# First weight loads as f32 with casts on ScalarE and VectorE, Q three tiles behind K, and the first FFN block's front between the last Q groups

**Profile.** One profiled execution on the slowest core, in us unless ns is written; L12 is line 12 of the kernel. 1 busy time (PEld: TensorE's weight loads), 2 busy tenths in 40 slices (PEclk: granted clock), 3 DMA queues, 4 the chain that ended last, 5 costly groups with the idle time before them and its releaser, 6 DMA issues.

```text
span 3027.8 us, 48784 instructions; the slowest of 8 cores (3013.3 to 3027.8 us)
## 1 busy us (share of the span) xinstructions
PE 2893.1 (96%) x18638; PEld 1782.6 (59%) x18962; DVE 2042.9 (67%) x2745; ACT 1730.2 (57%) x2715; POOL 444.1 (15%) x1047
## 2 busy tenths in 40 slices
PE   2999889999969999999999999999999999999998
PEld 1544444444436666666666666666666666666665
DVE  4644334343247888887778888877787878777886
ACT  0222222223247777777676777676767667777766
POOL 0111111001001111111111111121111111211111
PEclk8999999999989999999999999999999999999999
DMA  9238962222144455454444555444455555454544
GB/s 212 60 89 153 158 110 75 91 63 90 34 141 155 157 176 184 161 188 161 160 161 164 176 176 188 161 160 161 161 173 179 183 170 166 153 162 166 172 158 151
DMA packets 156981, 451.24 MB, mean 149 GB/s; under 512 B 15516, under 2 KB 48412, under 8 KB 155218
## 3 DMA queue, kind: packets, MB, share of 16 engines
q1 hardware_dynamic: 148258, 425.04, 43.6%
q0 software_dynamic: 8496, 23.07, 5.8%
HBM read 412.40 MB, written 67.11 MB: 158 GB/s over the span
## 4 chain that ended last, share of the span: by engine, by line
PE 93%; DMA 4%; issue 1%; another core or an unknown queue 1%; DVE 1%; ACT 0%; POOL 0%; SPq 0%; POOLq 0%; ACTq 0%; DVEq 0%
PE bk L697 29%; PE bk L759 29%; PE bk L621 7%; PE bk L383 7%; PE bk L396 7%; PE bk L365 7%; DMA wv<-wv_t 2%; DMA mscr<-mst 1%; PE bk L583 1%; DMA qscr<-qst 1%; PE bk L617 1%; PE bk L679 1%; PE bk L415 1%; PE bk L754 1%; PE bk L599 1%
## 5 line engine op out<-in xcount | busy, mean ns | idle before, releaser
L697 PE MATMUL bk<-xnF,w 128*128 128x256 bf16 x8192 | 938.6, 273 | 1.0 <-DVE xnF L686 1.0
L759 PE MATMUL bk<-w2r,yb 128*128 128x512 bf16 x3904 | 901.0, 379 | 13.3 <-issue 4.7
L697 PEld LDWEIGHTS bk<-xnF,w 128*128 128x128 bf16 x8192 | 801.4, 98 | 135.7 <-issue 1.6
L710 ACT ACTIVATE kbuf<-bk,b1s 128x256 int32<-128x256 f32 x1024 | 428.2, 470 | 556.2 <-PE bk L697 554.7
L759 PEld LDWEIGHTS bk<-w2r,yb 128*128 128x128 bf16 x4096 | 397.0, 98 | 447.8 <-issue 6.5
L732 DVE TENSOR_TENSOR y1b<-y1b,y0b 128x1024 f32<-128x1024 f32 x256 | 313.1, 1223 | 344.1 <-ACT y1b L723 343.2
L740 DVE SCALAR_TENSOR_TENSOR jbi<-jbi,y0b 128x1024 f32<-128x1024 f32 x256 | 312.4, 1220 | 3.4
L736 DVE TENSOR_TENSOR jbi<-jbi,y1b 128x1024 f32<-128x1024 int32 x256 | 311.9, 1218 | 0.0
L716 ACT ACTIVATE segb<-kbuf,cst 128x1024 int32<-128x1024 int32 x256 | 294.3, 1150 | 8.6 <-ACT kbuf L710 0.3
L388 ACT CAST vt<-bk 128x512 bf16<-128x512 f32 x128 | 75.0, 586 | 379.2 <-PE bk L383 379.2
L723 ACT ACTIVATE y1b<-segb,cst 128x1024 f32<-128x1024 int32 x256 | 290.2, 1133 | 0.0
(11 more groups left out here) (116 smaller groups left out, 2418.0 us busy)
## 6 DMA issues: line engine op xcount, KB each, us to landing
w2r<-w2scr SPq DMA_DIRECT2D x512, 512.0 KB, 4.8
xr<-xin SPq DMA_DIRECT2D x128, 512.0 KB, 7.6
yout<-rr SPq DMA_DIRECT2D x64, 512.0 KB, 3.1
qscr<-qst SPq DMA_DIRECT2D x128, 128.0 KB, 1.9
qf<-qscr SPq DMA_DIRECT2D x32, 512.0 KB, 6.4
w<-w_d POOLq DMA_DIRECT2D x8, 1024.0 KB, 12.0
mscr<-mst SPq DMA_DIRECT2D x32, 256.0 KB, 2.0
w2scr<-w_d POOLq DMA_DIRECT2D x8, 1024.0 KB, 21.2
```

The lines of the kernel that those rows point to most:

```text
L697: tt = p.T(lambda e, d=d, fc=fc, sub=sub: e.matmul(HB[a][:, sub * 256:sub * 256 + 256], lhsT=w1[:, d * FF + fc * 128:d * FF + fc * 128 + 1 ...
L710: t_k[(g, a)] = p.S(lambda s, sub=sub, fc=fc, o=o: s.activation(out=kbuf[g % 2][:, o:o + 256], in_=HB[a][:, sub * 256:sub * 256 + 256], fu ...
L759: tt = p.T(lambda e, f=f, pr=pr, n=n, s2=s2, hf=hf: e.matmul(ACC[n], lhsT=yb[q % 3][:, f * 256 + s2 * 128:f * 256 + s2 * 128 + 128], rhs=w ...
```

**Timings so far.**

| what | value |
|---|---|
| time, median of 3 runs | 3026.29 us (3025.9 to 3101.34) |
| profiled execution, its own time | 3029.61 us |
| its span, slowest core (all cores 3013.3 to 3027.8) | 3027.8 us |
| busy TensorE / VectorE / ScalarE | 2893.1 / 2042.9 / 1730.2 us |
| TensorE busy, 0 to 83.14 us, granted clock | 24.73 us, 0.88 |
| TensorE busy, 200 to 830 us, granted clock | 610.91 of 630 us, 0.99 |
| TensorE busy, 830 to 894 us, granted clock | 34.94 of 64 us, 0.79 |
| TensorE busy, 894 to 2980 us, granted clock | 2069.75 of 2086 us, 1.00 |

**Task.**

```python
x = x + layernorm(attn(layernorm(x)))      # x: 32 x 2048 x 1024, f32
x = x + layernorm(ffn(layernorm(x)))

def attn(x):                               # 16 heads of 64, kernel features
    Q, K, V = heads(x @ W.T + b)           # three weights, 1024 x 1024
    Qf = relu(Q * norm @ P.T) + 1e-6
    Kf = relu(K * norm @ P.T) + 1e-6
    KV, Ksum = Kf.T @ V, Kf.sum(rows)      # over the whole sequence
    return (Qf @ KV) / (Qf @ Ksum + EPS) @ Wo.T + bo

def ffn(x):                                # 1024 -> 4096 -> 1024
    h = fix8(x @ w1 + b1)                  # fix8: round to multiples of 2**-8
    h = fix8(piecewise_linear_gelu(h))
    return fix8(h @ w2 + b2)
```

**Change tried.** Wk, Wv and Wq come as f32 on SyncE's queue, in quarters and in the order in which TensorE uses them; VectorE and ScalarE cast each quarter to bf16, half each. The fold takes its two halves of the rows one after the other. Constants that are not used at once (`bvb`, the bias rows, Wo) come later, bk comes as 128 x 8 and is spread on the chip. K, V of tiles 0 to 3 run before the Q fold; Q follows K by three tiles. The last six Q chunks stand between the steps of the first block's front; its first reads (`load_q(0)`, `load_m(0)`) are issued in the last tile, and the KV-times-Wo chunks of the last sequence rotate over six buffers instead of two.

```diff
-        mst = [sb(f"mst{i}", 192.5 + 2 * i, D, BF16) for i in range(2)]
+        mst = [sb(f"mst{i}", k, D, BF16) for i, k in enumerate((192.5, 194.5, 136, 138, 140, 142))]
...
-        for t in range(4):
-            t_x[t] = p.dma("Y", f"x{t % 4}", xr[t], xtile[t])
-        for out, src in ((bkx, bkx_d), (bqn, bq_d), (msk3[64:67, 0:2], msk3_d), (bo3[64:67], bo3_d),
...
-        t_wk = p.dma("G", "gk", seg3(stk, 8), rows(wk_n))
-        t_wv = p.dma("G", "gv", seg3(wv, 8), rows(wv_t))
-        t_wq = p.dma("G", "gq", seg3(stq, 8), rows(wq_n))
+        def load_w(name, k, dst, src, *w):
+            return p.dma("Y", f"{name}{k}", seg3(dst, 8)[:, 2 * k:2 * k + 2, :],
+                         rows(src)[:, 2 * k:2 * k + 2, :], *w)
+
+        def cast_w(k, dst, src, t_src):
+            a, b = (slice((2 * k + i) * D, (2 * k + i + 1) * D) for i in range(2))
+            return [p.V(lambda v: v.tensor_copy(out=dst[:, a], in_=src[:, a]), t_src),
+                    p.S(lambda s: s.copy(out=dst[:, b], in_=src[:, b]), t_src)]
+
+        for out, src in ((pbf, pbd_d), (idb, idb_d), (bqn, bq_d), (bkn, bk_d)):
+            t_c0 = p.dma("Y", "c0", out, src)
+        t_x[0] = p.dma("Y", "x0", xr[0], xtile[0])
+        t_wk = [load_w("lk", k, wkf, wk_n) for k in range(4)]
+        t_x[1] = p.dma("Y", "x1", xr[1], xtile[1])
+        t_wv = [load_w("lv", k, wvf, wv_t) for k in range(4)]
+        for t in range(2, 4):
+            t_x[t] = p.dma("Y", f"x{t}", xr[t], xtile[t])
...
+        ln_aggr(0, *ln_stats(0))
+        ln_apply(0)
+        t_wkc = cast_w(0, stk, wkf, t_wk[0])
+        t_wkc += cast_w(1, stk, wkf, t_wk[1])
+        ln_transpose(0, None)
+        ln_evac(0)
+        t_wkc += cast_w(2, stk, wkf, t_wk[2])
+        fold("k", 0, stk, wkp, (0, 1, 2, 3), t_wkc, "SV")
+        t_wkc += cast_w(3, stk, wkf, t_wk[3])
+        t_fk = fold("k", 1, stk, wkp, (0, 1, 2, 3), t_wkc, "SV")
+        ln_aggr(1, *ln_stats(1))
+        ln_apply(1)
+        for t in range(4, 6):
+            load_x(t)
...
+        t_wq = [load_w("lq", k, wqf, wq_n, *t_wkc[2 * k:2 * k + 2]) for k in range(4)]
...
+        for t in range(NT):
+            if t == 0:
+                k_proj(0)
+                ln_transpose(1, t_te[0])
+                ln_evac(1)
+                t_wvc = cast_w(0, wv, wvf, t_wv[0])
+                t_wvc += cast_w(1, wv, wvf, t_wv[1])
+                k_proj(1)
+                for k in (2, 3):
+                    t_wvc += cast_w(k, wv, wvf, t_wv[k])
+                v_proj(0)
...
+            if t > 1:
+                k_proj(t)
+                k_floor(t)
+            if t == NT - 1:
+                load_q(0)
+                load_m(0)
+            v_proj(t)
+            if t == 3:
+                t_wqc = [x for k in range(4) for x in cast_w(k, stq, wqf, t_wq[k])]
+                for hf in range(2):
+                    t_fq = fold("q", hf, stq, wqp, (0, 1, 2, 3), t_wqc, "VS")
...
+            if 4 <= t < 8:
+                t_wof[t - 4] = load_w("wo", t - 4, stwo, wo_t, *t_wvc)
...
+            if t >= 3:
+                b, c = divmod(2 * (t - 3), 8)
+                q_proj(b, c)
+                q_proj(b, c + 1)
...
+        load_x2(0)
+        load_x2(1)
+        for k in range(4):
+            load_w2(k, t_ve[NT - 1])
+        kv_acc(NT - 1)
+        kv_out(s)
+        last_q(2)
         fr_den(0)
-        t_kte[s] = kv_transpose(s, t_te[NT - 1])
+        last_q(3)
         for k in range(2):
             fr_bc(0, k)
             fr_qn(0, k)
-        k_const(s, t_kte[s])
...
+        last_q(4)
         for k in range(2, 4):
             fr_bc(0, k)
             fr_qn(0, k)
+        last_q(5)
         fr_o(0, 0)
         fr_sq(0, 0)
...
+        kv_mask(s)
+        last_q(6)
         fr_x2(0, 0)
         fr_sq2(0, 0)
+        last_q(7)
+        t_kte[s] = kv_transpose(s, t_te[NT - 1])
+        k_const(s, t_kte[s])
         fr_o(0, 1)
         fr_sq(0, 1)
...
+        for c in range(4):
+            m_chunk(s, c, ((0, 1), (4, 5))[c % 2], c)
...
+        for c in range(4, 8):
+            m_chunk(s, c, ((0, 1), (4, 5))[c % 2], c % 6)
...
+        t_mend = [t_ms[(s, c, "st")] for c in range(2, 8)]
...
         for n in range(4, 6):
-            load_w2(n, t_lastm, t_ms[(s, 6, "st")], t_ms[(s, 7, "st")], t_mk[s], t_qe[127])
+            load_w2(n, t_lastm, *t_mend, t_mk[s], t_qe[127])
         load_q(1)
-        load_x2(2)
-        load_x2(3)
+        load_x2(2, *t_mend)
+        load_x2(3, *t_mend)
```

More of the change, by code:

```diff
@@ L109, in build_program @@
     pbd_d = inp("pbd_d", [128, 128])
-    bkx_d = inp("bkx_d", [128, D])
+    bk_d = inp("bk_d", [128, 8])
     bq_d = inp("bq_d", [128, 8])
@@ L140, in build_program @@
         w1 = sb("w1", 0, 8 * FF, BF16)
-        stk = sb("stk", 0, 8 * D, BF16)
-        stq = sb("stq", 16, 8 * D, BF16)
+        wkf = sb("wkf", 0, 8 * D, F32)
+        wvf = sb("wvf", 32, 8 * D, F32)
+        wqf = sb("wqf", 0, 8 * D, F32)
+        stk = sb("stk", 96, 8 * D, BF16)
+        stq = sb("stq", 112, 8 * D, BF16)
         stwo = sb("stwo", 32, 8 * D, F32)
@@ L167, in build_program @@
         msk3 = sb("msk3", 197.875, 4, F32)
+        bkn = sb("bkn", 198, 8, F32)
         bkx = sb("bkx", 184.25, D, F32)
@@ L211, in chunks @@
             return ap.rearrange("p (c j) -> p c j", c=n)
-        for out, src in ((pbf, pbd_d), (idb, idb_d)):
-            t_c0 = p.dma("Y", "c0", out, src)
         t_x = {}
-        for t in range(4):
-            t_x[t] = p.dma("Y", f"x{t % 4}", xr[t], xtile[t])
-        for out, src in ((bkx, bkx_d), (bqn, bq_d), (msk3[64:67, 0:2], msk3_d), (bo3[64:67], bo3_d),
[L220 to L223, removed]
         rows = lambda a: a.rearrange("(c p) d -> p c d", p=128)
         seg3 = lambda a, n: a.rearrange("p (c d) -> p c d", c=n)
-        t_wk = p.dma("G", "gk", seg3(stk, 8), rows(wk_n))
-        t_wv = p.dma("G", "gv", seg3(wv, 8), rows(wv_t))
-        t_wq = p.dma("G", "gq", seg3(stq, 8), rows(wq_n))
+        def load_w(name, k, dst, src, *w):
[13 more added lines that the diff above has]
+            t_x[t] = p.dma("Y", f"x{t}", xr[t], xtile[t])
         t_one = p.V(lambda v: v.memset(one, 1.0))
@@ L241, in build_program @@
         t_pbb = p.V(lambda v: v.tensor_copy(out=pbb, in_=pbf), t_pbf)
-        t_sel = p.dma("Y", "c2", sel[0:48], sel_d, t_z)
+        t_bkx = p.V(lambda v: v.tensor_copy(out=bkx.rearrange("p (c j) -> p c j", c=8),
+                                            in_=bkn.unsqueeze(2).to_broadcast([128, 8, 128])), t_c0)
         t_mv, t_rs, t_xn = {}, {}, {}
@@ L289, in ln_evac, with fold @@
                           t_tp[t], t_qmm.get(t // 4 - 2))
[L291 to L294, removed]
         t_fe = {}
-        def fold(name, src, dst, banks, t_src, ev, *w):
-            n = 0
+        def fold(name, hf, src, dst, banks, t_src, ev):
             for d in range(8):
[L302 to L317, removed]
@@ new lines, in fold @@
+                n = hf * 8 + d
+                i = banks[n % len(banks)]
+                for c in range(4):
+                    o = (hf * 4 + c) * D + d * 128
+                    tt = p.T(lambda e, o=o, c=c, i=i: e.matmul(
+                        bk[i][:, c * 128:c * 128 + 128], lhsT=src[:, o:o + 128], rhs=pbb,
+                        start=(c == 0), stop=(c == 3)),
+                        *((*t_src[4 * hf:4 * hf + 4], t_pbb, *t_free.get(i, ())) if c == 0 else ()),
+                        sig=(c == 3))
@@ L319, in build_program @@
+                out = dst[:, d * D + hf * 512:d * D + hf * 512 + 512]
+                if ev[n % len(ev)] == "S":
+                    t_free[i] = [p.S(lambda s, out=out, i=i: s.copy(out=out, in_=bk[i]), tt)]
+                else:
+                    t_free[i] = [p.V(lambda v, out=out, i=i: v.tensor_copy(out=out, in_=bk[i]), tt)]
+                t_fe[name] = [*t_fe.get(name, ())[-1:], *t_free[i]]
+            return tt
+        t_free = {}
         t_bq = p.T(lambda e: e.matmul(bk[7][:, 0:8], lhsT=pbf, rhs=bqn, start=True, stop=True),
-                   t_pbf, t_c1, sig=True)
+                   t_pbf, t_c0, sig=True)
@@ L323, in build_program @@
                                                lhsT=bkx[:, c * 128:c * 128 + 128], rhs=pbf,
[L324 to L328, removed]
+                                               start=True, stop=True),
+                       *((t_bkx,) if c == 0 else ()), sig=(c == 7))
         t_bqe = p.V(lambda v: v.tensor_copy(out=bqn, in_=bk[7][:, 0:8]), t_bq)
@@ L333, in build_program, with split3 @@
                 op0=ALU.add), t_bk)
[L334 to L339, removed]
+        ln_aggr(0, *ln_stats(0))
[12 more added lines that the diff above has]
+            load_x(t)
+        for out, src in ((msk3[64:67, 0:2], msk3_d), (bo3[64:67], bo3_d),
+                         (b23[64:67], b23_d), (b1s, b1_d),
+                         (mskb, mskb_d), (msk16, msk16_d.rearrange("p (c j) -> p c j", j=16))):
+            t_c1 = p.dma("Y", "c1", out, src)
```

(170 more changed lines are left out.)

**After the run.** Change in run time: -1.6%.

The kernel takes 2977.16 us (median of 4 runs, 2974.12 to 2979.78) against 3026.3 us before; the ratio is 0.9835, 95% interval 0.9816 to 0.9855, so 49 us or 1.65% faster, with the whole interval under 1. The profiled execution took 2974.12 us, its slowest core, core 5, 2972.3 us.

What follows compares the result with a forecast made beforehand. The prediction took TensorE to be waiting for data at the start and hand-over. It summed 3026 - 40 - 18, about 2968 us, and predicted 2969 us, 8 times in 10 between 2950 and 2995.

Steps and rivals of the forecast that it cites:

- a gain of 40 us at the start: Start, up to the Q fold: it ends near 65 us instead of 83.1 with three tiles more done, 18 + 21 + 1.
- none in the middle: Middle stage, between start and hand-over: nothing that sets the end changes there.
- 18 us at the hand-over: Last Q groups to first FFN block: of 29 us TensorE idle, 18 us are counted as gained.
- both main terms: The two forecast gains: about 40 us at the start and 18 us at the hand-over.
- 15.9 MB ahead of the Q fold: Start: with Wo and bvb later, these loads take about 53 us, from 3 us on; Wq lands near 56.
- the casts run behind the chunks: Start: casts follow the loads; by 58 us K is folded and K and V of four tiles done.
- The named mechanism: Hand-over: first Q-feature read (10.77 us) issued about 10 us ahead; six Q chunks (10.4 us) fill the front's latencies.
- The way to the other side: Start and hand-over: Wq only near 105 us, VectorE's front work delays last Q banks; both gains go, about 3035 us.

**Why the prediction was right.**

The forecast was 2969 us from a gain of 40 us at the start, none in the middle and 18 us at the hand-over; 2977 us was measured. Direction and mechanism held; both main terms were too large, 9 and 4 us, and 4 us of gain came where none was forecast, so the sum came nearer than its terms.

**Main cause.** In the kernel before, the loads ahead of and beside Wq held up TensorE at the start; moving Wo and bvb (4.7 MB) behind Wq, alone, brought the old kernel from 3025.9 to 3011.0 us. Of the rest of the 31 us that the start gained (core 5 in both traces, counted for the same number of Q chunks) some 6 hang on K and V of tiles 2 and 3 standing ahead of the Q fold: with the fold after tile 1 the first Q pair started at 79.1 instead of 73.4 us on the mean of the cores, a difference that the time itself (2980.3 against 2977.2 us) does not resolve. The other 9 or 10 us, among them what K and V of tile 1 hide, were not taken apart. The other large part is the hand-over from the last Q chunks to the first FFN block, 14.2 us counted in the same way. With it alone put back the changed kernel took 3000.0 instead of 2977.2 us; some 7.5 us of that difference are because the old order fits the changed kernel worse than it fitted the old one.

**Loads.** The forecast took 15.9 MB ahead of the Q fold at 300 GB/s of reads and put the landing of Wk, Wv and Wq at 19, 35 and 56 us. Measured, by the last issue and the longest time to landing: 21.0, 35.4 and 56.1 us. That the last agrees so well is in part two errors that cancel: some 16.8 MB had been moved by then, not 15.9, and 318 to 351 GB/s were reached between 10 and 50 us. That it is order and not the kind of queue was shown with the weights converted again by GpSimd's queue in the new order: 2973.8 us. The Trainium skill, "DMA: Bandwidth & Descriptors", section "Issuing engine by pattern", calls the hardware queues generally faster; here f32 loads did land sooner (Wk at 21.0 against 26.3 us), but they need casts, and the time was the same.

**The step that failed: "the casts run behind the chunks", so that four tiles of K and V are done by 58 us and the Q fold ends near 65 us.** On core 5 V of tile 3 ended at 64.7 us and the first Q pair, behind the fold, started at 73.8 us. The chain of waits after, core 5 (start us, us, what; pieces under 0.2 us left out), shows three places:

```profile
4.38 13.63 DMA wkf<-wk_n
...
27.61 6.04 PE bk L387 x16
33.67 0.69 DVE kf L392
34.36 0.61 DVE xnT L298
35.10 3.63 PE bk L387 x16
38.76 0.69 DVE kf L392
39.45 1.20 DVE wv L229 x2
...
61.22 3.47 PE bk L405 x16
64.71 0.59 ACT vt L410
65.30 3.78 ACT stq L230 x4
69.08 0.49 ACT wqp L318
...
73.82 3.61 PE bk L418 x16
```

First, K of tile 0 (27.6 to 33.7 us) took 6.04 us where later tiles take 3.45. The granted clock fell to 0.50, which is the 1.2 GHz level, at about 12 us, in a wait of 4.7 us, and rose to 1.00 again at about 32.5 us, after TensorE had been busy for most of the time from 23 us on (stretch, its length, busy us of the engines, granted clock, DMA share, GB/s):

```profile
20.00:30.00 10.00, 7.54 (x53) 5.51 (x52) 6.30 (x11) 6.50 (x10) 0.74 (x2) 0.50 1.01 351
```

The Trainium skill, "TensorE: Matmul & The Clock Gate", section "Part 1: The HAM clock gate", says that the slow level is the default and that activity lifts it; the trace agrees on the rise, with 3.63 us for K of tile 1 at a clock of 1.00, but not on the default, since it gives 1.00 for the first 12 us, before and during the first matmuls. Second, K of tile 1 waits 1.0 us for the copy of its transposed tile, and V of tile 0 waits 2.2 us for VectorE's last casts of Wv (39.5 to 40.7 us): Wv had landed at 35.4 us, but these casts stand in program order behind VectorE's addition for K of tile 1. Third, Wq had landed at 56 us, but its casts on ScalarE, 1.05 us each, stand in program order behind the copy of V of tile 3: 65.3 to 69.1 us. With these casts one tile earlier the fold followed V without a wait, and the first Q pair started 3.5 us sooner on the mean of the cores (69.9 against 73.4 us). So the third place is shown in the trace; the first two are read from it, make some 6 us together on core 5, and were not tried.

**Middle.** No gain was forecast, and 2.7 us was found on core 5, between K of tile 4 and V of the last tile: not fewer waits but 3.1 us less busy time, at a granted clock of 1.00 against 0.99. What in the change did that was not tried. Another 1.4 us came in the last stretch. Slowest core against slowest core would have shown more, but its waits before, 15.3 us, are that core's: the other seven waited 6.2 to 10.1 us, the eight cores after 5.3 to 9.1 us.

**Hand-over.** 18 us was forecast, all of it idle time, and 14.2 us came for the same number of chunks. The named mechanism held: with the first read of Q features issued earlier and Q chunks between the steps of the front, one of two waits for Q features is left, 7.0 us, the second read behind the last stores, and the first is gone. But idle time fell by 11.4 us only, from 28.2 to 16.8 us, where the forecast left 11. The other 2.8 us are busy time saved at the higher granted clock (0.89 against 0.80), which the forecast did not count: that the sum came near is luck to this extent. A wait of 4.5 us for ScalarE's copies of the KV-times-Wo chunks was not in it.

**The way to the other side,** loads in one queue blocking each other until Wq comes at 105 us, did not happen: Wq's quarters were issued at 34.7 to 38.7 us, behind two x tiles that wait for normalised ones, while the queue still had Wv and x under way, and landed at 56 us.

**What to carry to other kernels.**

Before changing how a load is made, list the bytes that stand ahead of it and move those that are needed later: here that alone gave 14 to 15 us with the old queue, while the new kind of load gave nothing that could be measured. An earlier first matmul is worth only what work can be done until the next load: with Wo and bvb moved, putting the first matmuls' constants in front as well gained nothing (3013.1 against 3011.0 us). When casts go to compute engines, place them by when the data lands: here Wq's lay ready from 56 us on while ScalarE's casts of them ran from 65.3 us on, behind work that stood ahead of them in the program. And compare the same core in two traces, not the slowest with the slowest.

**What the runs showed of the hardware.**

A start that is sooner but has gaps can run at the half clock: in the old kernel with Wo and bvb moved and the first constants in front, V of tile 0, after 7.1 us of waiting for Wv, took 6.57 us for its 16 matmuls instead of 3.45, at a granted clock of 0.54. And an idle stretch costs twice: with the hand-over put back in the changed kernel the same 263 instructions had 6.1 us more busy time (granted clock 0.77 against 0.89) beside 15.5 us more idle time.
